# A transformer layer on eight cores: small loads moved to the front of the queue, buffers moved, weight preparation started during the key combine

**Profile.** One profiled execution on the slowest core, in us unless ns is written; L12 is line 12 of the kernel. 1 busy time (PEld: TensorE's weight loads), 2 busy tenths in 40 slices (PEclk: granted clock), 3 DMA queues, 4 the chain that ended last, 5 costly groups with the idle time before them and its releaser, 6 DMA issues.

```text
span 1171.0 us, 13492 instructions; the slowest of 8 cores (1156.7 to 1171.0 us)
## 1 busy us (share of the span) xinstructions
PE 1076.2 (92%) x5414; PEld 503.2 (43%) x5414; DVE 624.4 (53%) x1133; ACT 499.8 (43%) x603; POOL 204.4 (17%) x132
## 2 busy tenths in 40 slices
PE   2779689899999988999779999999999999999998
PEld 0334244455444444444334444444444444444443
DVE  2432555556665747787536446447546646645311
ACT  2331477888888863655551222222222223122110
POOL 0000000202343350045530120210212112011010
PEclk9899989999999989999889999999999999999999
DMA  8662889998999994779994513523531541441241
GB/s 253 214 183 89 251 271 328 342 332 274 316 320 266 331 311 98 227 171 198 190 167 101 113 41 81 117 43 75 117 69 50 117 90 44 91 90 36 55 96 48
DMA packets 202318, 193.36 MB, mean 165 GB/s; under 512 B 169872, under 2 KB 173968, under 8 KB 194832
## 3 DMA queue, kind: packets, MB, share of 16 engines
q1 hardware_dynamic: 180448, 168.39, 53.0%
q10 hardware_dynamic: 21808, 24.12, 7.4%
HBM read 142.16 MB, written 29.36 MB: 146 GB/s over the span
## 4 chain that ended last, share of the span: by engine, by line
PE 61%; DMA 16%; ACT 8%; issue 7%; DVE 4%; POOL 3%; SPq 1%; ACTq 0%; DVEq 0%; POOLq 0%
PE ps L661 30%; PE ps L641 18%; PE ps L483 9%; DMA wst<-wuT 6%; DMA wst<-wdT 4%; DMA wst<-wgT 3%; POOL wst L399 2%; DMA keep<-wuT 2%; ACT wu L427 1%; DMA identh<-id_h 1%; PE ps L513 1%; ACT wst L413 1%; ACT wd L427 1%; ACT ek L1191 1%; ACT wg L427 1%
## 5 line engine op out<-in xcount | busy, mean ns | idle before, releaser
L661 PE MATMUL ps<-wg,aqT 128*128 128x512 fp8e4 x1024 | 245.4, 383 | 4.4 <-DVE aqT L1103 2.4
L661 PE MATMUL ps<-wu,aqT 128*128 128x512 fp8e4 x1024 | 244.1, 382 | 0.8 <-DVE hmid L1136 0.8
L1260 ACT ACTIVATE silu<-ps,l 128x512 f32<-128x512 f32 x128 | 87.7, 686 | 324.0 <-PE ps L661 317.0
L1136 DVE SCALAR_TENSOR_TENSOR hmid<-ps,l,silu 128x512 f32<-128x512 f32 x128 | 95.8, 748 | 138.7 <-PE ps L661 102.3
L661 PEld LDWEIGHTS ps<-wu,aqT 128*128 128x128 bf16 x1024 | 100.7, 99 | 125.0 <-issue 4.2
L661 PEld LDWEIGHTS ps<-wg,aqT 128*128 128x128 bf16 x1024 | 98.9, 99 | 117.4 <-DVE aqT L1103 3.0
L483 PE MATMUL ps<-wck,xT 128*128 128x512 bf16 x512 | 118.4, 386 | 9.5 <-ACT vst L1208 9.5
L1310 POOL TENSOR_SCALAR hmid<-hmid,hsc 128x1024 f32<-128x1024 f32 x64 | 70.4, 1118 | 308.1 <-DVE hsc L1157 308.1
L399 POOL TENSOR_SCALAR wst<-wst,msum 128x2048 f32<-128x2048 f32 x42 | 84.1, 2004 | 191.5 <-DMA wst<-wuT 93.2
L1128 DVE SCALAR_TENSOR_TENSOR xr<-ps,hsc,xr 128x512 f32<-128x512 f32 x32 | 24.0, 751 | 174.9 <-PE ps L641 174.9
L483 PE MATMUL ps<-wv,xT 128*128 128x512 bf16 x448 | 106.9, 394 | 0.0
(11 more groups left out here) (107 smaller groups left out, 1096.1 us busy)
## 6 DMA issues: line engine op xcount, KB each, us to landing
wst<-wuT SPq DMA_DIRECT2D x26, 1024.0 KB, 11.0
wst<-wgT SPq DMA_DIRECT2D x26, 1024.0 KB, 11.9
wst<-wdT ACTq DMA_DIRECT2D x19, 1024.0 KB, 6.9
xr<-x_own SPq DMA_DIRECT2D x32, 512.0 KB, 9.0
s_hq<-hqs SPq DMA_DIRECT2D x32, 512.0 KB, 4.1
wst<-wdT SPq DMA_DIRECT2D x13, 1024.0 KB, 9.9
xr<-x_oth SPq DMA_DIRECT2D x16, 512.0 KB, 9.7
y<-xr SPq DMA_DIRECT2D x16, 512.0 KB, 3.3
```

Source lines behind the costliest of these rows:

```text
L661: pe(lambda e, c=c: e.matmul(out, a[:, c * 128:c * 128 + 128], w8[:, c * DI + 512 * oc:c * DI + 512 * oc + 512], start=(c == 0), stop=(c = ...
L1136: dv(lambda e: e.scalar_tensor_tensor(hmid[:, 512 * oc:512 * oc + 512], U[oc % 2], l2[:, s + 6:s + 7], sl, op0=ALU.mult, op1=ALU.mult), [a ...
L1260: ac(lambda e: e.activation(silu[:, (oc % 2) * 512:(oc % 2) * 512 + 512], G[oc % 2], ACTF.Silu, bias=0.0, scale=l2[:, s + 5:s + 6]), [at(" ...
```

**Old kernel.**

| what | value |
|---|---|
| time, median of 3 runs | 1170.09 us (1166.48 to 1170.79) |
| the profiled execution's own time | 1172.75 us |
| its span on the slowest core (core 4) | 1171.0 us |
| spans of the 8 cores | 1156.7 to 1171.0 us |
| TensorE busy | 1076.2 us, 92% |
| VectorE, ScalarE, GpSimd busy | 53%, 43%, 17% |
| mean granted TensorE clock, core 4 | 0.977 |
| TensorE busy in 0 to 150 us | 96.8 us |
| TensorE busy in 150 to 450 us | 284.9 us |

**Task.**

```
n = layernorm(x)                                   # x: 4 x 4096 x 1024
q = softmax((n @ Wq.T + bq) @ Wfq.T + bfq, axis=-1)     # over all 1024
k = softmax((n @ Wk.T + bk) @ Wfk.T + bfk, axis=-1)
v = n @ Wv.T + bv                                  # then 16 heads of 64
ctx = (q k^T / rowsum(q k^T)) v                    # linear: q (k^T v)
x = x + ctx
h = layernorm(x)
# bitlinear: activations rounded to 8 bits per token,
# weights to -1/0/1 with scale 1/mean(|w|)
x = x + bitlinear(silu(bitlinear(h, w_gate)) * bitlinear(h, w_up), w_down)
```

**Change tried.** The two 128x128 identity matrices, used by the transposes, share one semaphore; both are now loaded first. The raw values of tiles 4 to 7 lie in four separate buffers in place of the staging ring `wst`, so all four of its buffers are open from the start; in return the biases `bfq` and `bv`, whose places two of these buffers take, are loaded at slot 8. Units 0 to 5 of pass 1 are loaded and summed during the key combine (`NPRE`), and units 6 on are spread over slots 4 on. The layernorm statistics of the first eight tiles are computed one tile ahead. In slots 0 to 7 the key-value product of tile i-1 stands behind the key logits of tile i+1 in TensorE's order; before, that of tile i stood there.

```diff
--- before.py
+++ after.py
@@ -33,6 +33,7 @@
 NWF = 3
 NP1 = 10
 NRET = 3
+NPRE = 6
 LAG = 3
 NXF = 6
 
@@ -167,7 +168,8 @@
     wd8 = sb("wd8", 32 * D, F8, rWC)
     wv = sb("wv", CH * D, BF16, rWV)
     vra = sb("vra", 4 * D, F32, rWC)
-    vrb = sb("vrb", 4 * D, F32, rWS)
+    vrb = [sb(f"vrb{k}", D, F32, o) for k, o in enumerate(
+        [rLG + 4096, rBV, rTM, rBB + 4096])]
     hmid = sb("hmid", DI, F32, rWV)
     xr = sb("xr", 4 * D, F32, rXR)
     lg = sb("lg", 2 * D, F32, rLG)
@@ -220,7 +222,7 @@
         return xTs[i if i < NE else (i - NE) % 5]
 
     def vraw(i):
-        return (vra if i < 4 else vrb)[:, (i % 4) * D:(i % 4 + 1) * D]
+        return vra[:, i * D:(i + 1) * D] if i < 4 else vrb[i - 4][...]
 
     sems = {}
     st = ExitStack()
@@ -342,19 +344,16 @@
                 (4 if i in cq_slot or TQ <= i < TKV - DEFER else 0)
                 for i in range(TKV - 2)]
     slot_units = {i: [] for i in range(TKV)}
-    for n in range(NA):
-        want = sum(slot_len[:3]) + (n + 1) * sum(slot_len[3:]) / NA
+    for n in range(NPRE, NA):
+        want = sum(slot_len[:4]) + (n + 1 - NPRE) * sum(slot_len[4:]) / (
+            NA - NPRE)
         slot_units[next(i for i in range(TKV - 2) if sum(
             slot_len[:i + 1]) >= want - 1e-6)].append(n)
     unit_slot = {n: i for i, l in slot_units.items() for n in l}
-
-    NB = len([n for n in range(NA) if unit_slot[n] < NE])
     wslot_of, k = [], 0
     for n, (ps_, w, u) in enumerate(units):
         if w < 2 and u in kept:
             wslot_of.append(None)
-        elif n < NB:
-            wslot_of.append(2 + n % 2)
         else:
             if n == NA:
                 k = 0
@@ -365,8 +364,7 @@
         if s is None:
             continue
         earlier = [m for m in range(n) if wslot_of[m] == s]
-        before[n] = (at("unit", earlier[-1]) if earlier else
-                     at("VE", 2 * s + 5) if s < 2 else None)
+        before[n] = at("unit", earlier[-1]) if earlier else None
     last_x = max(m for m in range(len(units)) if wslot_of[m] == NWST - 1)
 
     def wslot(n):
@@ -595,6 +593,8 @@
     pe_k(0)
     pe_k(1)
     for i in range(TKV):
+        if i == NE:
+            pe_kv(i - 1)
         if i >= NE:
             pe_v(i)
         if i in slot_q:
@@ -608,7 +608,10 @@
             pe_q(late_q[0])
         elif i:
             pe_k(i + 1)
-        pe_kv(i)
+        if i >= NE:
+            pe_kv(i)
+        elif i:
+            pe_kv(i - 1)
         if NE <= i + 2 < TKV:
             pe_xt(i + 2)
     pe_q(late_q[1])
@@ -704,11 +707,12 @@
         sp(f"dX{s}", xr[:, s * D:(s + 1) * D], xsrc(i),
            [at("XH", i - 4) if i >= 4 else None], ("x", i))
 
-    def load_bias(n, dst, done):
+    def load_bias(n, dst, done, after=()):
         sp("dC" + n, dst[...], b_in[n].ap().rearrange("(a d) -> a d", a=1)
-           .broadcast_to([128, D]), (), done)
+           .broadcast_to([128, D]), after, done)
 
     sp("dC0", identb[...], id_b.ap())
+    sp("dC0", identh[...], id_h.ap(), (), ("ids",))
     load_x(0)
     load_x(1)
     load_chunk(0)
@@ -717,7 +721,6 @@
     load_chunk(2)
     load_chunk(3)
     load_x(3)
-    sp("dC0", identh[...], id_h.ap(), (), ("ids",))
     for n in range(4, 8):
         load_chunk(n)
     for i in range(4, NE):
@@ -727,8 +730,12 @@
     for n in range(8, NV):
         load_chunk(n)
     load_bias("bfk", bkc, ("bfk",))
+    for n in range(4):
+        unit_load(n)
     for n in range(NV, NV + 8):
         load_chunk(n)
+    for n in range(4, NPRE):
+        unit_load(n)
 
     def load_xf(t):
         if t < 4:
@@ -745,9 +752,9 @@
         if i < 2:
             for n in range(NV + 8 + 4 * i, NV + 12 + 4 * i):
                 load_chunk(n)
-        if i == 2:
-            load_bias("bfq", bqc, ("bfq",))
-            load_bias("bv", bvb, ("biases",))
+        if i == NE:
+            load_bias("bfq", bqc, ("bfq",), [at("VE", 7)])
+            load_bias("bv", bvb, ("biases",), [at("VE", 5)])
         if 4 <= i < TKV - 4:
             load_x(i + 4)
         elif i >= TKV - 4:
@@ -929,21 +936,43 @@
     dv(lambda e: e.memset(cst[:, 1:2], -ROUND32))
     dv(lambda e: e.memset(kvs[...], 0.0), (), ("memset",))
 
-    casts = [[0], [1, 2], [3], [4, 5, 6, 7]]
-    for i in range(4):
-        dv_in(i)
-        for n in casts[i]:
-            cast_chunk(n)
-        dv_xte(i)
-    v_raw(0)
-    dv_in(4)
-    v_raw(1)
-    v_raw(2)
+    for i in range(2):
+        dv_stats(i)
+        ac_r(i)
+    cast_chunk(0)
+    cast_chunk(1)
+    dv_xh(0)
+    dv_xte(0)
+    dv_xh(1)
+    dv_stats(2)
+    ac_r(2)
+    cast_chunk(2)
+    cast_chunk(3)
+    dv_xte(1)
+    dv_xh(2)
+    dv_xte(2)
+    dv_stats(3)
+    ac_r(3)
+    for n in range(4, 8):
+        cast_chunk(n)
+    dv_xh(3)
+    dv_xte(3)
+    for i in (4, 5):
+        dv_stats(i)
+        ac_r(i)
+    dv_xh(4)
+    for i in range(3):
+        v_raw(i)
     dv_xte(4)
     v_raw(3)
+    dv_xh(5)
     for i in range(5, NE):
-        dv_in(i)
+        if i + 1 < NE:
+            dv_stats(i + 1)
+            ac_r(i + 1)
         dv_xte(i)
+        if i + 1 < NE:
+            dv_xh(i + 1)
         cast_chunk(2 * i - 2)
         cast_chunk(2 * i - 1)
         v_raw(i - 1)
@@ -962,8 +991,15 @@
     cke(3)
     cast_chunk(22)
     cast_chunk(23)
-    for m in range(4, CH):
-        cke(m)
+    unit_ac(0)
+    cke(4)
+    cke(5)
+    unit_ac(1)
+    unit_ac(2)
+    cke(6)
+    cke(7)
+    for n in range(3, NPRE):
+        unit_ac(n)
     dv(lambda e: e.tensor_tensor(bkc[...], bkc[...], AB[item_bank["BK"]],
                                  op=ALU.add),
        [at("BK"), at("bfk")], ("BKe",))
```

**Effect.** Faster: a run takes 2.7% less time than it did.

The changed kernel took 1140.2 us (median of 4 runs, 1133.8 to 1151.9) against 1170.4 us: a ratio of 0.973, with a 95% interval of 0.966 to 0.979. That is about 30 us, where 23 us had been forecast; 1140 lies in the stated range of 1136 to 1161.

A forecast was written before the change was run, and what follows sets the result against it. The first 150 us were taken as bound by TensorE's waits for small loads, for layernorm and evacuations held by program order, and for a weight unit; 12 + 7 + 6 - 3 + 1 = 23 us, so 1147 us, 8 in 10 between 1136 and 1161.

The forecast's parts named there:

- The first tiles: Start, values of tiles 0 to 3: with identities first, work follows the loads and ends at about 32 us; 12 us saved.
- Tiles 4 to 7: From 44.6 us to the key combine: statistics a tile ahead cut waits for normalised input; 7 us saved.
- The loss of 3 us by units 4 and 5: Before the first exponential on ScalarE: units 4 and 5 queue behind eight chunks; 3 us lost.
- The wait in slot 3: Slot 3: ScalarE waits 7.09 us for the first unit; the next is wanted a slot later; 6 us saved.
- The loop: The loop has 68 units in place of 74, valued at 1 us saved.
- The moved key-value product gives nothing: Slots 0 to 3: a chain of VectorE and ScalarE sets the pace, so the move gives nothing.
- The slower outcome that was feared: Later loads turn the start's gain into waiting; late units hold the first exponential over 10 us: 1177 us; slower, chance 0.03.

The follow-up runs named there:

- the units alone: The changed kernel with the identity load, the order of the first eight tiles and the key-value products put back as before; 1166.2 us, ratio 0.996.
- the start alone: The kernel before with both identities loaded first and the statistics of the first eight tiles one tile ahead; 1150.8 us against 1176.4 us, ratio 0.979.

**Why the prediction was right, and which terms it mis-sized.**

The forecast was 1147 us, as a sum of gains of 12, 7, 6 and 1 us and a loss of 3. The measured time is 1140.2 us against 1170.4. The direction and the places of gain or loss that it named were right. Two terms were too small, tiles 4 to 7 (7 us, measured 11.4) and the loop (1 us), and a new wait of 7 us was not in it. That the sum still came within 7 us is in part luck, since the loop's larger gain and the new wait have opposite signs.

**The main cause.** Two thirds of the gain come from the first 55 us: with the identities first and the statistics one tile ahead, and nothing else of the change, the feed-forward part starts 22.2 us earlier, and the kernel took 1150.8 us against 1176.4. The other third comes from the first units of the feed-forward weights, taken out of the loop and put where DMA lay idle: with them alone the feed-forward part starts 11.9 us earlier. All of the change gives 34.4 us on the same cores, so the two gains add, within 1 to 3 us, and neither needs the other.

**The first tiles, forecast 12 us.** Measured 10.4 us. A 32 KB identity, issued at 6.26 us behind eight loads of 512 KB, landed at 19.70 us, and no transpose could start before. The other identity, of the same size and issued first, landed 1.9 us after its issue. With the late one put back behind the tiles, the rest of the change kept, tiles 0 to 3 end 7.7 us later and the feed-forward part starts 8.0 us later; with only the order of VectorE and ScalarE put back, tiles 0 to 3 end 1.2 us later. The Trainium skill ("DMA: Bandwidth & Descriptors", "Queues, rings and completion order") says that on each DMA engine descriptors are consumed in ring order; the 13.4 us from issue to landing of so small a load agree.

**Tiles 4 to 7, forecast 7 us.** Measured 11.4 us; this is a term that was mis-sized. The forecast took 7 us for the waits for the normalised input, of which it had one of 2.38 us; on core 4 they are 3.63, 2.38 and 2.38 us. It put the matmuls and transposes of this stage at 17 us, which is their length at full clock, while in the kernel before they take 21.0 us: the waits also cost clock. The stage is 12.7 us shorter on core 3 of the changed kernel than on core 4 of the kernel before; 8.2 us of that are waits (12.8 to 4.6) and 4.2 us matmuls and transposes (21.0 to 16.8). Windows of the kernel before, core 4 (start:end and length in us; busy us of PE, PEld, DVE, ACT and POOL; granted clock; DMA share; GB/s):

```profile
45.00:50.00 5.00, 0.62 (x8) 0.45 (x8) 3.83 (x6) 1.94 (x4) 0.00 (x0) 0.93 0.99 315
50.00:55.00 5.00, 3.96 (x16) 2.04 (x17) 3.51 (x6) 1.08 (x2) 0.00 (x0) 0.50 0.66 256
...
65.00:70.00 5.00, 3.58 (x15) 1.84 (x16) 3.31 (x6) 1.44 (x4) 0.00 (x0) 0.66 0.52 180
```

and of the changed kernel, core 3, at the same work:

```profile
33.00:38.00 5.00, 3.11 (x26) 1.89 (x27) 4.21 (x8) 2.14 (x5) 0.00 (x0) 1.00 1.03 375
38.00:43.00 5.00, 5.00 (x31) 2.51 (x30) 4.27 (x8) 2.75 (x5) 0.00 (x0) 1.00 1.00 330
```

After TensorE had done 0.62 us of work in 45 to 50 us, the granted clock was 0.50, the lower of its two levels (1.2 GHz), and the 16 matmuls of tile 4 took 5.72 us; after the change they take 3.62 us at full clock. The Trainium skill ("TensorE: Matmul & The Clock Gate", "What's actually happening") knows these two levels, the lower one for an idle array, and the rows agree. With VectorE's and ScalarE's old order put back into the changed kernel, the waits of 3.63, 2.38 and 2.38 us come back, the stage up to the key combine grows from 21.3 to 32.4 us, and the feed-forward part starts 12.6 us later.

**The loss of 3 us by units 4 and 5**, which stand before the first exponential on ScalarE. Measured 2.1 us, from the combine's end to the first exponential; ScalarE waits 4.96 and 1.12 us for the two. The combine itself is 0.9 us longer in the mean, but that is not their cost: on a single core it takes 27.8 or 29.5 us, and the longer one stands on one of the eight cores before, on five after, and on six in the kernel with the new start and the moved products, which has no early units.

**The wait in slot 3, forecast 6 us.** ScalarE waited 7.09 us there for the first unit. The idea that a slot later is enough for the next unit was right: its wait is 0.25 us. With the early units alone the fifth key exponential comes 26.7 us after the first in place of 31.4, so the term was worth 4.7 us.

**The loop, forecast 1 us.** This is the other term that was mis-sized. Up to the end of the query combine 10.2 us are gained, less than half of it in slot 3, and in slots 16 to 31 another 10.6, less 7.0 us lost between the two: 13.8 us in place of 7 for slot 3 and loop together. What the forecast left out is that TensorE waited all through the loop for the scaled values `vst`, which ScalarE makes in program order behind its work on the units. Up to the end of the query combine ScalarE stands at units that have not landed, 23.0 us before (core 4) and 13.6 us after (core 3). In slots 16 to 31 it hardly waits for a landing itself (0.9 us before). There it is busy with units, or waits for GpSimd, which rounds first and which in its turn waits for the units to land; the program puts 42 units into these slots before and 39 after. Waits of the kernel before in slots 16 to 31 (core 4, 266 to 440 us: us in total, times, longest) are

```profile
PE ps L483 <- ACT vst L1208: 5.8, 4, 1.9
ACT wg L427 <- POOL wst L399: 5.3, 4, 2.0
PE ps L550 <- ACT vst L1208: 4.8, 2, 3.7
...
ACT wu L427 <- POOL wst L399: 4.0, 3, 1.6
```

and those of the changed kernel (core 3, 245 to 408 us)

```profile
ACT wg L425 <- POOL wst L397: 3.4, 3, 1.6
...
PE ps L481 <- ACT vst L1244: 0.8, 1, 0.8
PE ps L548 <- ACT vst L1244: 0.2, 1, 0.2
```

The longest of TensorE's waits, in the kernel before, shows the chain:

```profile
422.81 1.97 POOL L399 TENSOR_SCALAR wst<-wst,msum 128x2048 f32<-128x2048 f32 x1 [6.49 <-DMA wst<-wgT]
...
424.81 2.00 ACT L427 ACTIVATE wg<-wst,cst 128x2048 fp8e4<-128x2048 f32 x1 [1.99 <-POOL wst L399]
428.05 2.00 ACT L427 ACTIVATE wg<-wst,cst 128x2048 fp8e4<-128x2048 f32 x1 [1.24 <-POOL wst L399]
...
432.71 1.05 PE L550 MATMUL ps<-vst,ek 128*128 128x129 bf16 x8 [3.70 <-ACT vst L1208]
```

In three of the five waits of over 1 us ScalarE had waited for no unit and had only their work ahead of `vst`. With six units less in the loop TensorE's waits for `vst` there fall from 10.6 to 1.0 us. The kernel with the units alone shows the same: 2.4 us of such waits (core 5), and 162.8 us for slots 16 to 31 in place of 173.9.

**The 7 us that came as a new wait** the forecast did not have. In all five kernels that have the early units, and in none of the three without, the stretch from the end of the query combine to the first query logits in slot 16 is 30.6 to 31.9 us long and not 23.8 to 24.2. There ScalarE waits 6.84 us for a `wg` unit that stays in SBUF. Its place is that of the matrices of the query combine, so its load is issued only when that is done (215.71 us). Spreading the remaining units anew put this unit in slot 13 and no longer in slot 14, right behind the end of the combine. That this is the whole of the 7 us is read from the trace, and was not run by itself.

**"The moved key-value product gives nothing."** Right in the sum, wrong in the reason. The forecast said that VectorE and ScalarE set the pace of slots 0 to 3. That holds for slots 2 and 3, where TensorE waited 1.49 and 1.62 us for the scaled values, but the logits of tile 2 had stood behind the first product, which waits for the whole softmax of tile 0; with only the products put back the exponential of tile 2 starts 15.2 us after the first, and with the move 10.0 us. This gain of 5.2 us runs out: 4.4 us are left at tile 4, 3.4 at tile 5, 1.6 at the end of the query combine, and 0.6 us at the feed-forward part. ScalarE reaches the chunks of Wfq earlier than they land (3.86 us) and then the units. Without the early units it is gone by tile 4, in one wait of 7.18 us for the first unit.

**The slower outcome that was feared**, the loads of the loop taking back what the start gains, did not come: with the start alone, the stretch from the first key exponential to the end of the query combine took 125.8 us (127.6 before) and slots 16 to 31 174.6 us (173.9). The loads move with the work: each is released by a buffer that is freed earlier too, and DMA had idle stretches before (0.56 busy in 50 to 75 us, 0.16 in 100 to 125) to take them.

**What to carry to other kernels.**

Look at what is issued ahead of a small load that the first real work needs; sending it first moved the first tile's load by 0.5 us here (issued at 1.98 us in place of 1.51). Where engines work in program order, a short chain over two engines (statistics, a reciprocal root, a normalisation) belongs one tile ahead of the tile that needs it, and a wait of some microseconds on TensorE is to be priced with the slow clock that follows it: here 5.72 us in place of 3.62 for one tile. When a queue of prefetches is moved forward, check each of them for a buffer that frees only at a certain point of the program, for the move can bring its consumer right behind that point, as it did here at a cost read as 7 us.

**What the runs showed of the hardware that was not expected.**

Cores of one run differ in the granted clock over hundreds of microseconds: with the key-value products back, four cores had 0.97 or 0.98 between 95 and 430 us and four had 0.89 or 0.90, in one execution of one program, and the latter began the feed-forward part at 446 to 450 us, the former at 421 to 430. With the units alone the four cores of one die had 0.94 and began it at 454 to 459 us, the others 0.97 to 0.99, and began it at 437 to 453 us. A gain of 12 us, plain in the trace, was not visible in the time of the slowest core.

The mean of 0.89 hides a step to a third value, beside 1.00 and 0.50. Windows of cores 5 and 7, of one die, in the run with the key-value products back:

```profile
110.00:250.00 140.00, 129.64 (x742) 64.05 (x741) 84.73 (x126) 102.26 (x144) 11.80 (x6) 0.99 0.90 305
110.00:250.00 140.00, 134.69 (x645) 62.11 (x643) 74.02 (x106) 89.40 (x128) 5.87 (x3) 0.81 0.82 266
```

Core 7 was granted 0.81 there, and again 1.00 from 272 to 350 us. In every run where 0.81 occurs, cores 0 and 1, 2 and 3, 4 and 5, 6 and 7 have it in pairs, for nearly the same stretches, up to 15 us at a time with the units alone and 146 us at once here. It never occurs in the feed-forward part, where TensorE is busy all the time (granted clock 1.00 from 600 to 1100 us on seven cores and 0.99 on one). What brings it on stays open.
